# One kernel of a vision-transformer layer on eight cores: a new order of all engines' programs

### Which function is being tuned?

```python
x = patches of 16 x 16 x 3, 196 tokens an image                  # [64, 196, 768]
h = einsum("bnd,de->bne", x, tok_W) + tok_b                      # [64, 196, 192]
u = layernorm(h)
z_star = softmax(einsum("bnc,ch->bhn", u, W_A), axis=-1)         # 12 heads
out[b,h,i] = sum_j z_star[b,h,(j - i) % N] / N * V[b,h,j]        # V = u @ W_V
h = h + out @ W_proj + b_proj
X = l2_normalize(layernorm(h)); logits = X . l2_normalize(slot_params) * scale
D = softmax(logits, over tokens); C = softmax(logits, over the 32 slots)
H = gelu((D^T X) @ W_down + b_down); Y = C @ (H @ W_up + b_up)
return h + Y
```

### Which lines change?

Only the order of the calls changes, and where the unused products stand; no call other than `keep_warm` is added or dropped. On TensorE the embeddings of images 3, 4 and 5 stand in one run, the forward transforms behind them. On ScalarE the patches of images 4, 5 and 6 are split before the first `normed`, those of image 7 after `normed(3)`, and the table of Exp is loaded later. GpSimd and VectorE follow the same order. In the second half, cut short here, single calls move by one to four places and `keep_warm` is spread over more places.

```diff
--- before.py
+++ after.py
@@ -432,22 +432,22 @@
                 nc.gpsimd.memset(m[CH:CH + 1, :, :], 1.0).then_inc(s_fill, 1)
             pool.wait_ge(s_fill, 3)
             rstd(0)
+            rstd(1)
+            patches_low(5)
+            rstd(2)
             sums(0)
-            rstd(1)
-            value_weights_low()
-            rstd(2)
             sums(1)
             sums(2)
-            patches_low(5)
             rstd(3)
+            value_weights_low()
+            rstd(4)
             sums(3)
             slot_roots()
-            rstd(4)
+            rstd(5)
             sums(4)
             sums(5)
-            rstd(5)
+            rstd(6)
             sums(6)
-            rstd(6)
             sums(7)
             crossed(0)
             crossed(1)
@@ -588,7 +588,6 @@
             act.dma_start(b_tok[:, :],
                           tok_b.rearrange("(o e) -> o e", o=1).to_broadcast([128, DIM])).then_inc(s_btok, 16)
             act.wait_ge(s_fill, 1)
-            load_table(ACT.Exp, 0)
             tok_weights_high(0)
             chunk_high(0, 0)
             tok_weights_high(1)
@@ -598,40 +597,41 @@
             chunk_high(1, 0)
             chunk_high(1, 1)
             chunk_high(1, 2)
+            load_table(ACT.Exp, 0)
             chunk_high(2, 0)
             chunk_high(2, 1)
             chunk_high(2, 2)
             patches_high(3)
+            patches_high(4)
+            patches_high(5)
+            value_weights_high()
+            patches_high(6)
             normed(0)
-            value_weights_high()
-            patches_high(4)
             normed(1)
             normed(2)
-            patches_high(5)
             spectra_high(0)
-            patches_high(6)
-            values_out(0)
-            patches_high(7)
             normed(3)
             spectra_high(1)
+            patches_high(7)
+            normed(4)
+            normed(5)
             spectra_high(2)
             spectra_high(3)
+            values_out(0)
             values_out(1)
+            normed(6)
             values_out(2)
-            normed(4)
-            normed(5)
-            normed(6)
             values_out(3)
             spectra_high(4)
+            normed(7)
             spectra_high(5)
-            normed(7)
             heads_exp(0)
+            soft_out(0)
             values_out(4)
-            soft_out(0)
-            values_out(5)
             spectra_high(6)
             coefs(0)
             spectra_high(7)
+            values_out(5)
             values_out(6)
             values_out(7)
             mixed_sine(0)
...
@@ -895,57 +895,57 @@
             chunk_low(0, 0)
             tok_weights_low(1)
             chunk_low(0, 1)
+            chunk_low(0, 2)
             tok_weights_low(2)
-            chunk_low(0, 2)
             chunk_low(1, 0)
             chunk_low(1, 1)
             chunk_low(1, 2)
             embedded(0)
             chunk_low(2, 0)
-            stats1(0)
-            moments(0)
             chunk_low(2, 1)
             chunk_low(2, 2)
-            shift(0)
+            stats1(0)
+            patches_low(3)
+            moments(0)
             embedded(1)
             stats1(1)
-            patches_low(3)
+            patches_low(4)
+            shift(0)
             moments(1)
             embedded(2)
             stats1(2)
+            embedded(3)
+            moments(2)
+            stats1(3)
+            patches_low(6)
             shift(1)
-            moments(2)
-            patches_low(4)
             shift(2)
-            embedded(3)
-            stats1(3)
-            moments(3)
-            spectra_low(0)
             embedded(4)
             stats1(4)
-            patches_low(6)
+            moments(3)
+            embedded(5)
+            square_slots()
             shift(3)
+            stats1(5)
+            spectra_low(0)
+            spectra_low(1)
+            moments(4)
             patches_low(7)
-            spectra_low(1)
-            square_slots()
-            embedded(5)
-            stats1(5)
-            spectra_low(2)
-            moments(4)
-            scale_slots()
-            spectra_low(3)
+            embedded(6)
             shift(4)
-            embedded(6)
             stats1(6)
             moments(5)
+            spectra_low(2)
+            spectra_low(3)
+            embedded(7)
             shift(5)
-            embedded(7)
             stats1(7)
...
@@ -1275,98 +1275,103 @@
             embed_chunk(2, 1)
             embed_chunk(2, 2)
             embed(3)
+            embed(4)
+            embed(5)
             forward(0)
-            embed(4)
+            forward(1)
+            embed(6)
             values(0)
-            forward(1)
-            embed(5)
             forward(2)
+            values(1)
             forward(3)
-            values(1)
+            embed(7)
             values(2)
-            embed(6)
-            embed(7)
             values(3)
             forward(4)
             forward(5)
             head_tokens(0)
+            forward(6)
             values(4)
+            turn_soft(0)
+            forward(7)
+            head_coefs(0)
             values(5)
-            turn_soft(0)
-            forward(6)
-            head_coefs(0)
-            forward(7)
             values(6)
             values(7)
             inverse(0)
-            keep_warm(2, before_combine=True)
+            keep_warm(1, before_combine=True)
             head_tokens(1)
-            keep_warm(6, before_combine=True)
+            keep_warm(5, before_combine=True)
             project(0)
-            keep_warm(1, before_combine=True)
+            keep_warm(5, before_combine=True)
             turn_soft(1)
             inverse(1)
             head_coefs(1)
-            keep_warm(4, before_combine=True)
             inverse(2)
+            keep_warm(1, before_combine=True)
             project(1)
-            keep_warm(6, before_combine=True)
+            keep_warm(1, before_combine=True)
             inverse(3)
             project(2)
+            inverse(4)
             keep_warm(1, before_combine=True)
-            inverse(4)
+            project(3)
+            keep_warm(1, before_combine=True)
+            inverse(5)
             keep_warm(4, before_combine=True)
-            project(3)
-            inverse(5)
-            keep_warm(2, before_combine=True)
             project(4)
             inverse(6)
             keep_warm(3, before_combine=True)
             project(5)
+            keep_warm(5, before_combine=True)
             inverse(7)
+            keep_warm(5, before_combine=True)
+            project(6)
+            keep_warm(4, before_combine=True)
+            turn_units(0)
+            keep_warm(3, before_combine=True)
+            project(7)
+            keep_warm(2, before_combine=True)
+            turn_units(1)
             keep_warm(6, before_combine=True)
-            project(6)
-            turn_units(0)
-            turn_units(1)
-            keep_warm(2, before_combine=True)
-            project(7)
             turn_units(2)
-            keep_warm(5, before_combine=True)
+            keep_warm(1, before_combine=True)
             turn_units(3)
-            keep_warm(6, before_combine=True)
+            keep_warm(8, before_combine=True)
+            logits(0)
+            keep_warm(7, before_combine=True)
             turn_units(4)
-            keep_warm(5, before_combine=True)
-            logits(0)
+            keep_warm(1, before_combine=True)
             turn_units(5)
-            keep_warm(3, before_combine=True)
...
```

More of the change, by code:

```diff
@@ L646, in _ @@
             mixed_sine(6)
+            mixed_sine(7)
             unit(0)
-            mixed_sine(7)
             unit(1)
             unit(2)
+            unit(3)
             turned_units(0)
             turned_units(1)
-            unit(3)
-            unit(4)
             turned_units(2)
             turned_units(3)
+            unit(4)
             logits_out(0)
@@ L659, in _ @@
             turned_units(5)
+            turned_units(6)
             dispatch_exp(0)
-            turned_units(6)
             turned_units(7)
-            combine_exp(0)
             dispatch_out(0)
@@ L666, in _ @@
             dispatch_exp(1)
+            dispatch_out(1)
+            combine_exp(0)
             slots_out(0)
-            dispatch_out(1)
             combine_exp(1)
             load_table(ACT.Gelu, 1)
+            slots_out(1)
             gelu(0)
             combine_out(0)
-            slots_out(1)
+            gelu(1)
+            y_out(0)
             combine_out(1)
-            y_out(0)
-            gelu(1)
             y_out(1)
@@ L915, in _ @@
             stats1(2)
+            embedded(3)
+            moments(2)
+            stats1(3)
+            patches_low(6)
             shift(1)
-            moments(2)
-            patches_low(4)
             shift(2)
-            embedded(3)
-            stats1(3)
-            moments(3)
-            spectra_low(0)
```

(113 more changed lines are left out.)

### What did one profiled run look like?

One profiled execution on the slowest core, in us unless ns is written; L12 is line 12 of the kernel. 1 busy time (PEld: TensorE's weight loads), 2 busy tenths in 40 slices (PEclk: granted clock), 3 DMA queues, 4 the chain that ended last, 5 costly groups with the idle time before them and its releaser, 6 DMA issues.

```text
span 107.2 us, 2457 instructions; the slowest of 8 cores (102.3 to 107.2 us)
## 1 busy us (share of the span) xinstructions
PE 92.8 (87%) x937; PEld 87.0 (81%) x937; DVE 71.8 (67%) x221; ACT 48.2 (45%) x118; POOL 47.2 (44%) x54
## 2 busy tenths in 40 slices
PE   5803999999969579999999997999999999999850
PEld 5703999998969579999899887988999989888620
DVE  0005968897785694055636798899999996952880
ACT  5005844843861903804855512211119948495100
POOL 4000003498796383355340997488993740000000
PEclk9995579999999966999999999999999999999999
DMA  1798989996910000000000000000000000000185
GB/s 35 149 187 252 265 312 300 251 246 161 353 42 26 8 0 0 3 6 0 0 0 6 0 0 0 0 3 0 0 6 3 0 6 0 0 6 0 44 247 159
DMA packets 4893, 8.24 MB, mean 77 GB/s; under 512 B 463, under 2 KB 4016, under 8 KB 4882
## 3 DMA queue, kind: packets, MB, share of 16 engines
q1 hardware_dynamic: 4738, 7.99, 25.9%
q10 hardware_dynamic: 144, 0.10, 0.9%
HBM read 6.89 MB, written 1.20 MB: 75 GB/s over the span
## 4 chain that ended last, share of the span: by engine, by line
PE 46%; DMA 22%; issue 9%; POOL 8%; DVE 8%; ACT 3%; DVEq 0%; SPq 0%; POOLq 0%
PE bank L1025 42%; DMA x_raw<-in_x 22%; POOL u_spec L410 4%; PE bank L1173 3%; DVE x_lo L691 2%; ACT xln L482 2%; DVE h L862 2%; POOL sumdif L394 1%; POOL v_cross L405 1%; POOL sumdif L395 1%; DVE z_n L741 1%; PE bank L1192 1%; DVE h L699 1%; DVE st L706 1%; ACT x_hi L476 0%
## 5 line engine op out<-in xcount | busy, mean ns | idle before, releaser
L1025 PE MATMUL bank<-w_tok_hi,x_hi 128*98 128x192 f32 x96 | 25.6, 266 | 5.3 <-DVE x_lo L691 5.0
L1025 PE MATMUL bank<-w_tok_lo,x_hi 128*98 128x192 f32 x96 | 25.3, 263 | 0.0
L1025 PE MATMUL bank<-w_tok_hi,x_lo 128*98 128x192 f32 x96 | 25.2, 263 | 0.0
L1025 PEld LDWEIGHTS bank<-w_tok_hi,x_hi 128*98 128x98 f32 x96 | 16.9, 176 | 5.7 <-DVE w_tok_lo L868 5.3
L1025 PEld LDWEIGHTS bank<-w_tok_lo,x_hi 128*98 128x98 f32 x96 | 16.9, 176 | 0.0
L1025 PEld LDWEIGHTS bank<-w_tok_hi,x_lo 128*98 128x98 f32 x96 | 16.8, 175 | 0.0
L386 POOL TENSOR_TENSOR rstd<-var,neg_halves 98x2 f32<-98x2 f32 (+1 forms) x7 | 8.1, 1161 | 18.2 <-issue 16.0
L1025 PE MATMUL bank<-w_tok_hi 128*98 128x192 f32 x97 | 14.1, 269 | 0.0
L1025 PE MATMUL bank<-w_p,mix 96*98 96x192 f32 (+1 forms) x64 | 11.9, 328 | 0.1
L410 POOL TENSOR_TENSOR u_spec<-v_own,v_cross 98x384 f32<-98x384 f32 x8 | 8.7, 1090 | 7.3 <-DVE v_own L751 6.0
L1025 PEld LDWEIGHTS bank<-w_tok_hi 128*98 128x98 f32 x97 | 10.5, 164 | 0.6 <-issue 0.6
(11 more groups left out here) (112 smaller groups left out, 203.5 us busy)
## 6 DMA issues: line engine op xcount, KB each, us to landing
x_raw<-in_x SPq DMA_DIRECT2D x5, 588.0 KB, 11.9
x_raw<-in_x SPq DMA_DIRECT2D x9, 196.0 KB, 8.0
out<-h SPq DMA_DIRECT2D x8, 147.0 KB
w_tok<-in_w_tok SPq DMA_DIRECT2D x3, 192.0 KB, 8.2
pack<-in_pack SPq DMA_DIRECT2D x1, 514.0 KB, 10.7
pack<-in_pack SPq DMA_DIRECT2D x1, 375.2 KB
pack<-in_pack SPq DMA_DIRECT2D x1, 162.0 KB, 9.6
w_vz<-in_w_vz SPq DMA_DIRECT2D x1, 153.0 KB, 9.7
```

Source lines behind the costliest of these rows:

```text
L1025: return nc.tensor.matmul(dst, lhsT, rhs, start=start, stop=stop)
```

### What were the times without the change?

| what | us |
|---|---|
| time, median of 3 executions (lowest, highest) | 108.16 (107.25, 108.44) |
| span of the profiled execution, slowest core (all cores: 102.3 to 107.2) | 107.2 |
| TensorE busy with matmuls | 92.8 |
| VectorE busy | 71.8 |
| ScalarE busy | 48.2 |
| GpSimd busy | 47.2 |

### What was predicted before the run?

TensorE was taken as the bound, briefly starved mid-span; 3.6 us removed less 1.5 us of new idling leaves 2.1 us, minus some 0.3 us by the end: 108.2 - 1.8 = 106.4 us, range 103.8 to 109.0 us.

### What happened to the run time?

Run time went up by 3.8%.

| | us, median (lowest to highest) |
|---|---|
| kernel before | 107.88 (107.25 to 108.44), 4 executions |
| changed kernel | 111.78 (111.44 to 112.30), 4 executions |
| ratio, 95% interval | 1.038 (1.034 to 1.042) |

The change makes the kernel slower by 3.8%, outside the range given. Its profiled execution took 111.94 us; the spans of its cores run from 106.3 to 110.2 us, against 102.3 to 107.2 before. In some executions one die runs at a lower clock; the ratios and their intervals leave these out and the medians do not, so that a ratio can differ from the quotient of its medians.

What follows compares the result with a forecast made beforehand.

Steps and rivals of the forecast that it cites:

- The stall of 1.9 us and the clock loss of 1.7 us: Mid-span around forward(3): TensorE's idling for its sums and the lowered clock after it should go, 3.6 us on the path.
- The clock term: From 34 to 46 us: granted clock of 0.87 and 0.85 against 1.00 later, 1.7 us of full-clock work to regain.
- forward(0) can't start before about 33 us: First half: normed(0) to normed(2) stand behind image 6's split, holding forward(0) to about 33.4 us; 1.5 us new idling charged.
- The wait of embedding 5 for its low part: First half, TensorE: embedding 5 still needs its low part from GpSimd; counted within the 1.5 us of new idling.
- The gain at the handover: Handover to the second half: 2.1 us gained should mostly carry to the end, minus some 0.3 us, as instruction numbers are unchanged.
- The other side: Near 30 us: late image 6 idles TensorE 3 us or more, clock falls, fillers delay logits; 109.5 us; slower by over 1%: 0.18.

### Why was the prediction wrong?

The main cause of the slower time is two orders inside the change, neither of them the one argued about. One is on GpSimd: `rstd(4)`, the power for the norm of images 4 and 5, stands ahead of `sums(3)`, the sums and differences of image 3. It waits for the variance of images 4 and 5 while the normed image 3 lies ready, so that TensorE, whose next call, the forward transform of image 3, needs these sums, stops for 1.6 us on all eight cores and runs at a lowered clock after it on five. With only these two calls exchanged in the changed kernel it took 109.27 us against 107.42, and the ratio to the kernel before fell from 1.038 to 1.015; with only their exchange made in the kernel before it took 113.89 us against 107.24, a ratio of 1.064. The other is the order of the second half: from the first combined spectrum (the end of `crossed(0)`) to the last output it takes 46.6 us where the order before takes 44.1, on every core, and with the old one put back the changed kernel took 109.18 us against 107.42. Which moves of this half cost the 2.5 us stays open: with two of them undone, `slot_max(0)` ahead of `unit(7)` and `expert_up(1)` behind `combine(2)`, 0.8 us came back in the trace. With both orders undone, and the load of the Exp table put back at the start, the kernel took 106.36 us against 107.42, 0.990 of before.

Point by point:

- *The stall of 1.9 us and the clock loss of 1.7 us ahead of and behind forward(3) should go.* This is the step that failed, twice. The stall was read from the slowest core and taken for the kernel's: in the kernel before it was 1.88 us on core 7, 1.13 us on core 1 and at most 0.25 us on six cores, so that there were not 3.6 us to win: core 5 of the same execution had neither the stall nor the fall of the clock and spanned 105.7 us against core 7's 107.2, which leaves 1.5 us. (The clock term itself was nearly right, at 1.4 to 1.6 us for the 1.7 us forecast: from the end of `sums(3)` to the first combined spectrum core 7 took 21.9 us and the others 20.3 to 20.5, and in the changed kernel the five cores whose clock fell took 17.1 us and the other three 15.5.) And its releaser was followed on ScalarE alone. The row said that TensorE waited for the sums on GpSimd; before, they came late because ScalarE stood at the transfer of image 7, and that hold was indeed removed: ScalarE split image 7 at 38.64 us, behind the normalisation of image 3. The diff moves `rstd(4)` in front of them on GpSimd, in the same hunk as the low part of image 5 that the prediction did count, and this hold was not followed.
- *forward(0) can't start before about 33 us, 1.5 us of idling for it.* The moment was right: it started at 33.30 us on core 7. The price was too high for the changed kernel: the products of embedding 5 ran up to it, and what followed was one wait of 0.43 us for the next sums. On three of the eight cores another gap opened, of 0.9 to 1.5 us near 25 us, ahead of embedding 4, which waited for VectorE to empty its bank. The wait of embedding 5 for its low part, which the forecast named, was 0.4 us on one core here, and 0.8 to 1.0 us on three of the eight in the kernel with both orders and the table load undone.
- *The gain at the handover mostly carries to the end.* Wrong in kind. The second half was argued from equal numbers of instructions and of unused products; its own order lost 2.5 us, the same with an early and with a late start. No reason was given why equal numbers should make two orders equal.
- *The other side: image 6 late on the slowest core, TensorE idle for 3 us near 30 us, filler products delaying logits.* The time named, 109.5 us, was nearer than the forecast, but by luck in its first part: the split of image 6 began without a wait at 27.46 us on core 7, and the clock near 30 us was at 1.00. Logits and slots did come late: `slot_max(0)` starts 29.9 us after the first combined spectrum, before 28.2 us (means of the cores). How much of it the unused products did was not isolated.
- *The table of Exp.* The prediction left it out. It puts 1.28 us on ScalarE's path at the start, but with this load alone back in its old place the kernel took 1.041 (1.036 to 1.047) of before, no gain.
- *What the order of embeddings is worth.* A gain of 1.8 us or 1.7% was forecast. Once the holds are taken away there is one of 1.0% (0.4 to 1.6%), but that it has this sign is no proof of the forecast's reason, a removed stall that six of the eight cores did not have. What in the new order makes it was not isolated.

### What carries over to other kernels?

When a change reorders in-order programs, follow every engine of the chain to the call on the path, above all the call ahead of it on the engine that feeds it: a call that stands too early there holds all behind it, while exchanged it cost nothing here, since it waits anyway (the same `rstd(4)` began 0.08 us after its variance was ready on every core, whether first or second). Check a stall from the page on all cores before it is counted as a gain; this one stood on two of eight, behind waits of 2.18 and 1.45 us for the transfer of image 7, and at most 0.25 us of it on the others. And a half of the program that only "starts earlier" has an order of its own, which is to be priced separately.

### What did the runs show of the hardware?

GpSimd and VectorE held each other up for whole instructions. In the changed kernel on core 7 GpSimd took the low part of image 5, and a VectorE instruction on 98 x 2 elements, which takes 0.17 us elsewhere, took 2.54 us and ended 0.03 us after it (one such instruction took 2.1 to 2.7 us on every core); later the power of 98 x 4 elements took 2.19 us beside VectorE's low part of image 7 (1.38 us), against 1.02 us in the kernel before with no low part beside it, both the same on all eight cores:

```profile
27.20 2.76 POOL L378 TENSOR_TENSOR x_lo<-x_raw,x_hi 128x1176 fp32r<-128x1176 f32 x1 [1.12 <-ACT x_hi L472]
...
27.45 2.54 DVE L717 TENSOR_SCALAR var<-mv 98x2 f32<-98x2 f32 x1
...
39.65 0.17 DVE L717 TENSOR_SCALAR var<-mv 98x4 f32<-98x4 f32 x1
39.84 1.38 DVE L685 TENSOR_TENSOR x_lo<-x_raw,x_hi 128x1176 fp32r<-128x1176 f32 x1
39.90 2.19 POOL L386 TENSOR_TENSOR rstd<-var,neg_halves 98x4 f32<-98x4 f32 x1 [2.58 <-DVE var L717]
```

The same power in the kernel before, core 7:

```profile
40.20 1.02 POOL L386 TENSOR_TENSOR rstd<-var,neg_halves 98x4 f32<-98x4 f32 x1 [0.39 <-DVE var L717]
```

The Trainium skill, in the page "SBUF — State Buffer", section "SBUF: two separate sides", says that the two engines share a pair of ports by an exclusive lock: a GpSimd instruction, and a VectorE instruction in a two-port mode or with two inputs in SBUF, exclude each other, and whichever starts first keeps the pair to its end. The trace agrees. It added 1.2 us (2.19 less 1.02) to `rstd(4)`, and so to the hold described above, a share that was not isolated by a run.
